# A two-layer transformer kernel whose second mixture of experts is computed by pairs of experts in halves of the rows, with the gates applied to the outputs

## What was changed

The two experts of a pair now have their first products in the two halves of TensorE's rows (64 values each; the contracted rows are made twice, once for each half), with the bias in ScalarE's relu. Their outputs go to the two halves of one bank, ScalarE takes them out with the bias added, VectorE multiplies them by the gates (spread for both experts in one product), and GpSimd sums four pairs of a chunk (VectorE for the last chunk). The bias row of ones and the product with b2 are gone. Three chunks are encoded, contracted and routed, and the first two pairs multiplied, between the steps of the last chunk's projection and normalisation. The gates are worked out for 12 tiles and then for 4, as sigmoids of the difference of the two largest logits; one copy of the turned gates is kept.

```diff
-            w11 = sb("w11", [M1 + 1, E1 * HID1], scope=a1)
+            w11 = sb("w11", [2 * M1, NP1, HID1], scope=a1)
+            for c in range(NC - 1):
+                e_ = eoT[:, c % 2, :]
+                pool.wait_ge(hh_act, NP1 * c + 2)
+                if c >= 2:
+                    pool.wait_ge(exp1_psum, 2 * (c - 1))
+                link(g.tensor_tensor(e_, ybuf1[:, c % 2, 0, :], ybuf1[:, c % 2, 1, :], ALU.add))
+                pool.wait_ge(hh_act, NP1 * c + 3)
+                link(g.tensor_tensor(e_, e_, ybuf1[:, c % 2, 2, :], ALU.add))
+                pool.wait_ge(hh_act, NP1 * (c + 1))
+                g.tensor_tensor(e_, e_, ybuf1[:, c % 2, 3, :], ALU.add).then_inc(eoT_ready, 1)
...
+            def relu1(n):
+                act.wait_ge(hh_psum, n + 1)
+                if n >= 4:
+                    act.wait_ge(yy_psum, n - 3)
+                for a in range(2):
+                    e = 2 * (n % NP1) + a
+                    a_.activation(rbuf1[:, n % 4, a, :], bank(2 * (n % 2) + a), ACT.Relu, bias=b11[:, e:e + 1])\
+                      .then_inc(relu_done, 1)
+            def leave1(n):
+                c, p = divmod(n, NP1)
+                act.wait_ge(yy_psum, n + 1)
+                if c >= 2:
+                    act.wait_ge(eoT_ready, c - 1)
+                a_.activation(ybuf1[:, c % 2, p, :], bank(4), ACT.Identity, bias=b21[:, p:p + 1]).then_inc(yo_ready, 1)
...
             def hidden1(n):
-                c, e = divmod(n, E1)
+                c, p = divmod(n, NP1)
                 if n >= 2:
-                    pe.wait_ge(relu_done, n - 1)
-                mm(bank(n % 2), w11[:, HID1 * e:HID1 * (e + 1)], contT[:, CW * c:CW * (c + 1)],
-                   start=True, stop=True).then_inc(hh_psum, 1)
+                    pe.wait_ge(relu_done, 2 * (n - 1))
+                for a in range(2):
+                    half = slice(M1 * a, M1 * (a + 1))
+                    last = mm(bank(2 * (n % 2) + a), w11[half, p, :], contT[half, CW * c:CW * (c + 1)],
+                              start=True, stop=True)
+                last.then_inc(hh_psum, 1)
             def weights1(n):
+                c, p = divmod(n, NP1)
+                pe.wait_ge(wT_ready, NC + c + 1)
+                if n:
+                    pe.wait_ge(hh_act, n)
+                else:
+                    pe.wait_ge(gate_read, 2)
+                mm(bank(5), sel1[:, 2 * p:2 * p + 2, :].rearrange("k a m -> k (a m)"), wTb[:, CW * c:CW * (c + 1)],
+                   start=True, stop=True).then_inc(wb_psum, 1)
             def output1(n):
+                c, p = divmod(n, NP1)
+                pe.wait_ge(relu_done, 2 * (n + 1))
+                if n:
+                    pe.wait_ge(yo_ready, n)
+                for a in range(2):
+                    last = mm(ps[M1 * a:M1 * (a + 1), 4, :], w21[:, 2 * p + a, :], rbuf1[:, n % 4, a, :],
+                              start=True, stop=True)
                 last.then_inc(yy_psum, 1)
...
-            for n in range(E1):
-                hidden1(n)
-            turn_weights(1, PARTS * E1, wpart)
+            encode(0)
+            pe.wait_ge(attended, 2)
+            aux(1, ("aoT", NC - 1), LATE1)
+            encode(1)
+            contract(0)
+            aux(1, ("out", NC - 1), LATE1)
+            encode(2)
+            contract(1)
+            route(0)
+            contract(2)
+            route(1)
+            route(2)
+            hidden1(0)
+            hidden1(1)
+            aux(1, ("lnT", NC - 1), LATE1)
+            encode(NC - 1)
+            contract(NC - 1)
+            route(NC - 1)
             pe.wait_ge(sel_ready, 1)
-            for n in range(NC * E1):
-                weights1(n)
-                if n + E1 < NC * E1:
-                    hidden1(n + E1)
-                if n % 2 and n >= 3:
-                    output1(n - 2)
+            for c in range(NC - 1):
+                turn_gates(c)
+            for n in range(NC * NP1):
+                if n + 2 < NC * NP1:
+                    hidden1(n + 2)
+                weights1(n)
+                output1(n)
+                c, p = divmod(n, NP1)
+                if n == NP1 + 1:
+                    turn_gates(NC - 1)
+                if c and p == 2:
+                    expand1(c - 1)
+                if c and p == 3:
+                    decode1(c - 1)
...
             def weigh1(n):
-                dve.wait_ge(relu_done, n + 1)
+                c, p = divmod(n, NP1)
+                dve.wait_ge(yo_ready, n + 1)
                 dve.wait_ge(wb_psum, n + 1)
-                if n >= 4:
-                    dve.wait_ge(yy_psum, (n - 4) // 2 + 1)
-                v.tensor_tensor(hbuf1[:, n % 4, :], rbuf1[:, n % E1, :], bank(2 + n % 2), ALU.mult)\
-                 .then_inc(hh_act, 1)
+                y_ = ybuf1[:, c % 2, p, :]
+                v.tensor_tensor(y_, y_, bank(5), ALU.mult).then_inc(hh_act, 1)
```

More of the change, by code:

```diff
@@ L86 @@
 HB = 3
+NP1 = E1 // 2
+LD_FFN1 = 21
 def slot_items(s):
@@ L447, in adaln_two_layers @@
         Ls = range(2)
-        ld_x = [sem(f"ld_x{c}") for c in range(NC)]
+        ld_x, ld_xrest = sem("ld_x"), sem("ld_xrest")
         ld_c, ld_mod, ld_att0, ld_out0, ld_rel, ld_att1, ld_ffn0, ld_ffn1 = (sem(n) for n in (
@@ L553, in adaln_two_layers @@
             LATE.turned[step] = NC if LATE.turned[step] else 0
+        late1 = [("aoT", NC - 1), ("out", NC - 1)] + [("ln", NC - 1, j) for j in range(3)] + [("lnT", NC - 1)]
+        LATE1 = one_bank(late1, late_psum, late_read, sum(count_use(step, 0, 0)[0] for step in late), 6)
         def bank(b):
@@ L698, in _ @@
             load(benc[:], t["L1_ffn_b_enc"].rearrange("(a p) -> p a", p=P), ld_ffn1)
[L699 to L704, removed]
+            for a in range(2):
+                load(ws2c[:, :, M1 * a:M1 * (a + 1)], t["L1_ffn_W_s2c"].rearrange("(a p) m -> p a m", p=P), ld_ffn1)
+                load(bs2c[M1 * a:M1 * (a + 1), :], t["L1_ffn_b_s2c"].rearrange("(p a) -> p a", a=1), ld_ffn1)
+            load(wr1[:], t["L1_ffn_Wr"], ld_ffn1)
+            load(br1[:], row("L1_ffn_br", E1), ld_ffn1)
+            for a in range(2):
+                load(w11[M1 * a:M1 * (a + 1), :, :], t["L1_ffn_W1"].rearrange("(n a) m h -> a m n h", a=2)[a], ld_ffn1)
+                load(b21[M1 * a:M1 * (a + 1), :], t["L1_ffn_b2"].rearrange("(n a) m -> a m n", a=2)[a], ld_ffn1)
+            load(b11[:], t["L1_ffn_b1"].rearrange("e h -> h e"), ld_ffn1)
             load(w21[:], t["L1_ffn_W2"].rearrange("e h m -> h e m"), ld_ffn1)
[L706 to L707 removed]
             for a in range(2):
@@ L938, in _ @@
                 general1()
+            pool.wait_ge(ld_ffn1, 16 * LD_FFN1)
+            pool.wait_ge(xn_ready, 4 * NC)
+            link(g.tensor_tensor(lngr[:], lngr[:], rows[:, 1, 1, :], ALU.mult))
+            link(g.tensor_tensor(lnbr[:], lnbr[:], rows[:, 1, 1, :], ALU.mult))
+            g.tensor_tensor(x[:], x[:], lnbr[:].unsqueeze(1).to_broadcast([P, NT, D]), ALU.add).then_inc(xb_ready, 1)
+            for c in range(NC - 1):
[8 more added lines that the diff above has]
+                g.tensor_tensor(e_, e_, ybuf1[:, c % 2, 3, :], ALU.add).then_inc(eoT_ready, 1)
         @block.scalar
@@ L1079, in _, with encoded @@
             attend(1)
-            act.wait_ge(ld_ffn1, 16 * 19)
-            for c in range(NC):
+            act.wait_ge(ld_ffn1, 16 * LD_FFN1)
+            def encoded(c):
                 for a in range(2):
@@ L1086, in _, with contracted, shares @@
                         act.wait_ge(cont_psum, c - 1)
[L1087 to L1096, removed]
+                    a_.activation(sp_e[:, c % 2, a, :], bank(enc_bank(c, a)), ACT.Sigmoid, bias=benc[:, a:a + 1])\
+                      .then_inc(enc_act, 1)
+            def contracted(c):
+                act.wait_ge(cont_psum, c + 1)
+                a_.activation(contT[:, CW * c:CW * (c + 1)], bank(4), ACT.Identity, bias=bs2c[:, 0:1])\
+                  .then_inc(cont_ready, 1)
+            def shares(i):
+                act.wait_ge(gate_d, NC + i + 1)
+                lo, hi = GATES1[i]
+                a_.activation(gsm[:, lo:hi, 3], gsm[:, lo:hi, 0], ACT.Sigmoid)
+                a_.activation(gsm[:, lo:hi, 2], gsm[:, lo:hi, 0], ACT.Sigmoid, scale=-1.0).then_inc(gate_e, 1)
+            def relu1(n):
[6 more added lines that the diff above has]
+                      .then_inc(relu_done, 1)
             def squash1(c):
+                if c == 0:
+                    act.wait_ge(cont_psum, NC)
                 for a in range(2):
@@ L1102, in squash1 @@
                         act.wait_ge(dec_psum, c - 1)
-                    nc.scalar.activation(sp_e[:, c % 2, a, :], bank(6 + a), ACT.Sigmoid, bias=bc2s[:, a:a + 1])\
+                    a_.activation(sp_e[:, c % 2, a, :], bank(6 + a), ACT.Sigmoid, bias=bc2s[:, a:a + 1])\
                       .then_inc(exp1_act, 1)
[L1106 to L1110, removed]
-            for n in range(E1):
-                relu1(n)
-            for n in range(NC * E1):
```

(170 more changed lines are left out.)

102 lines of the change are left out of this document (44 added, 58 removed).

## The program it belongs to

```python
spikes_enc = sigmoid(x @ W_enc + b_enc)            # 128 -> 256
cont = spikes_enc @ W_s2c + b_s2c                  # 256 -> 64
probs = softmax(cont @ Wr + br)                    # 8 experts
topk_w, topk_idx = top_k(probs, 2)
topk_w = topk_w / topk_w.sum(-1)
gate = sum(one_hot(topk_idx, 8) * topk_w)
h = relu(einsum('tm,emh->eth', cont, W1) + b1)     # 64 -> 128, each expert
y = einsum('eth,ehm->etm', h, W2) + b2             # 128 -> 64, each expert
expert_out = einsum('etm,te->tm', y, gate)
spikes_moe = sigmoid(expert_out @ W_c2s + b_c2s)   # 64 -> 256
decoded = spikes_moe @ W_dec + b_dec               # 256 -> 128
return layernorm(decoded, ln_g, ln_b)              # then scaled and added to x
```

## Where the time went without the edit

| What | Value |
|---|---|
| median time of three runs | 1487.35 us (1486.84 to 1490.75) |
| span of the profiled execution | 1484.3 us |
| busy over the span: TensorE / ScalarE / VectorE / GpSimd | 87% / 73% / 41% / 10% |
| relu, 128x512 (L1110) | 597 ns each, 32 of them |
| gate times relu, 128x512 (L2331) | 686 ns each, 32 of them |
| busy from 1330 to 1340 us: TensorE / VectorE, granted clock | 3.29 / 7.59 us, 0.50 |
| busy from 1370 to 1380 us: TensorE / VectorE, granted clock | 8.46 / 8.12 us, 0.50 |
| granted clock 1380 to 1420 / 1420 to 1440 / 1440 to 1460 us | 0.50 / 0.93 / 0.84 |
| last decode (L1625) on the chain of waits | 1464.14 us, 1.98 us long |

### Profiler output for the unedited kernel

One profiled execution on the slowest core, in us unless ns is written; L12 is line 12 of the kernel. 1 busy time (PEld: TensorE's weight loads), 2 busy tenths in 40 slices (PEclk: granted clock), 3 DMA queues, 4 the chain that ended last, 5 costly groups with the idle time before them and its releaser, 6 DMA issues.

```text
span 1484.3 us, 21235 instructions
## 1 busy us (share of the span) xinstructions
PE 1293.2 (87%) x8454; PEld 471.9 (32%) x8459; DVE 615.0 (41%) x1533; ACT 1078.9 (73%) x1006; POOL 148.8 (10%) x163
## 2 busy tenths in 40 slices
PE   5799999999999978888876788999999999978996
PEld 4222222232222217775453222222222222223232
DVE  6545453444345334221634566243242243224236
ACT  2499989999999974443321678999989999963131
POOL 2241000000000702561400000000000000000000
PEclk9799999999999998999987799999999999988588
DMA  2123212112421326881101000000000000000000
GB/s 64 43 76 104 59 58 57 58 58 76 136 70 47 118 79 194 275 266 56 29 1 33 0 1 0 1 2 1 1 1 1 1 1 1 1 1 2 0 0 28
DMA packets 67316, 74.26 MB, mean 50 GB/s; under 512 B 12928, under 2 KB 58715, under 8 KB 67212
## 3 DMA queue, kind: packets, MB, share of 16 engines
q1 hardware_dynamic: 58540, 44.43, 9.9%
q0 software_dynamic: 8672, 28.41, 6.0%
HBM read 63.55 MB, written 13.48 MB: 52 GB/s over the span
## 4 chain that ended last, share of the span: by engine, by line
PE 58%; ACT 15%; issue 13%; DVE 13%; DMA 1%; SPq 0%; DVEq 0%; POOL 0%; ACTq 0%; POOLq 0%
PE ps L1333 19%; ACT sb_pr L1007 13%; PE ps L1313 11%; PE ps L1472 3%; PE ps L1480 3%; PE ps L1588 2%; PE ps L1504 2%; PE ps L1227 2%; PE ps L1490 2%; DVE sb_pr L1996 2%; DVE sb_yb L1732 2%; PE ps L1609 1%; DVE ps L2003 1%; PE ps L1235 1%; DVE sb_hib L1712 1%
## 5 line engine op out<-in xcount | busy, mean ns | idle before, releaser
L1007 ACT ACTIVATE sb_pr<-ps 128x1536 f32<-128x1536 f32 (+1 forms) x684 | 934.3, 1500 | 61.3 <-PE ps L1313 52.8
L1333 PE MATMUL ps<-sb_pr,sb_vh 128*9 128x512 f32 x3072 | 409.7, 606 | 1.5 <-DVE sb_pr L1996 1.3
L1313 PE MATMUL ps<-sb_qst,sb_kst 32*128 32x512 f32 (+3 forms) x1664 | 275.6, 480 | 37.3 <-ACT sb_pr L1007 27.5
L1313 PEld LDWEIGHTS ps<-sb_qst,sb_kst 32*128 32x128 f32 x1664 | 109.6, 185 | 390.8 <-ACT sb_pr L1007 348.2
L1996 DVE TENSOR_TENSOR sb_pr<-sb_pr,sb_tb 128x1024 f32<-128x1024 f32 (+7 forms) x108 | 111.1, 1063 | 78.9 <-ACT sb_pr L1007 77.6
L1333 PE MATMUL ps<-sb_pr,sb_vlo 128*9 128x512 f32 x1024 | 135.8, 603 | 2.6 <-DVE sb_pr L1996 2.4
L1313 PE MATMUL ps<-sb_qst,sb_kB 32*128 32x512 f32 (+3 forms) x576 | 103.9, 470 | 22.9 <-ACT sb_pr L1007 22.4
L2003 DVE TENSOR_TENSOR ps<-ps,sb_dtri 128x384 f32<-128x384 f32 (+2 forms) x128 | 52.1, 430 | 114.6 <-PE ps L1313 114.6
L1058 ACT ACTIVATE sb_hb<-ps,sb_wring 128x128 f32<-128x128 f32 x184 | 52.5, 369 | 59.7 <-PE ps L1472 59.7
L1313 PEld LDWEIGHTS ps<-sb_qst,sb_kB 32*128 32x128 f32 x576 | 41.2, 186 | 154.5 <-ACT sb_pr L1007 138.2
L2009 DVE COPY sb_ot<-ps 128x512 f32<-128x512 f32 x32 | 22.1, 690 | 157.1 <-PE ps L1333 157.1
(11 more groups left out here) (308 smaller groups left out, 1119.9 us busy)
## 6 DMA issues: line engine op xcount, KB each, us to landing
sb_tb<-relrows SPq DMA_DIRECT2D x32, 768.0 KB
wcat<-in_L_ffn_W_dram SPq DMA_DIRECT2D x16, 256.0 KB, 7.1
hs<-sb_zrow SPq DMA_DIRECT2D x1, 2944.0 KB, 16.0
ys<-sb_ysb SPq DMA_DIRECT2D x46, 64.0 KB
sb_hsb<-hs SPq DMA_DIRECT2D x10, 256.0 KB, 5.7
sb_x<-in_L_attn_x_dram SPq DMA_DIRECT2D x4, 256.0 KB, 5.3
sb_w<-in_L_ffn_sW_dram SPq DMA_DIRECT2D x4, 256.0 KB
out_dram<-sb_fo SPq DMA_DIRECT2D x4, 256.0 KB, 2.3
```

The source lines that it names most:

```text
L1007: a_.activation(probs(L, lo, hi), ps[:, b:b + hi - lo, :], ACT.Exp).then_inc(exp_done[L], 1)
L1313: last = mm(ps[:, n % (SL * SLOTS), lo:hi], keys(v, g)[part, P * kb:P * (kb + 1)], qst[part, b % 2, v, lo:hi], start=True, stop=True)
L1333: last = mm(ps[32 * h:32 * h + VM, 6 + b % 2, :], v_[:, kb, GH * g + h, 0:VM], probs(L, GH * t + h, GH * t + h + 1)[:, 0, :], start=(kb == ...
```

## Timing with the edit

Change in run time: -3.4%.

The changed kernel takes 1436.78 us (median of four runs, 1433.14 to 1441.35) against 1488.55 us before (1486.84 to 1490.75): a ratio of 0.9658, 95% interval 0.9637 to 0.9679, so 51.8 us less. The ratio of a later kernel is to runs of the kernel before on its own chip; executions of one kernel can differ by the clock that they were granted, and where they spread by it, all of them are told.

The account below looks back on a forecast made before the run. TensorE was taken to bound the loop, a serial VectorE and TensorE chain the stretch ahead. Loop start near 1356 us, pairs 48 or 71, expansion and decoding 10 or 17, tail 18: ends near 1433 or 1463; predicted 1449, range 1431 to 1468.

Parts of the forecast that it names:

- The stretch ahead of the loop: From the attention's last copy to the loop's first product: 28 us of TensorE plus 4 us for gates, gaining 17 us.
- A pair of experts: In the loop: 3.0 us a pair at the high clock, 4.45 at the low one; sixteen pairs 48 or 71 us.
- the hidden products would run side by side in halves of the rows: In the loop: with one gate product, TensorE's work per pair falls from 3.75 to 2.4 us (high clock), 7.0 to 4.45 (low).
- Which clock the loop would get: In the loop: not derivable, more of the high clock expected; span ends near 1433 us at high, 1463 at low.
- the middle of both ends: Whole kernel: the middle of the high-clock and low-clock ends, 38 us gained, 1449 us.
- Expansion and decoding of three chunks: In the loop, on top of the pairs: they add 10 us at the high clock or 17 at the low one.
- What follows the last output: At the kernel's end: some 18 us remain after the last output, 20.5 before the change.
- The way to a slower kernel: In the loop: hidden products not side by side, single banks serialising at low clock, 8.0 us a pair, ending near 1520; slower 0.02.

## Afterwards

### Why the prediction was right in its direction and too small in its size

Forecast were 1449 us, 1431 to 1468; measured were 1436.78. The gain was 51.8 us where 38 were forecast.

The main cause of the measured outcome: the second feed-forward's loop takes 56.9 us instead of 90.3. Some 23 of these 33 us are TensorE's clock, and some 10 the shorter work in the loop. The old loop spent its first 47 us at 1.2 GHz. With filler products that kept the old kernel at the high clock there, it took 1469.23 us and its profiled span fell by 17.9 us, with 5.3 us of filler in it; without the filler its loop would have taken 67.2 us, by subtraction. What each part of the shorter work gives (one gate product for two, side by side hidden products, no biases' product) no run separates. The second cause is the stretch ahead of the loop, 17.2 us shorter. There, three chunks are encoded while the last one is still being normalised. With that work put back behind the last normalisation the new kernel took 1447.83 us, 11 us more, and its loop stayed as it was.

- The stretch ahead of the loop was forecast as 28 us of TensorE and 4 to turn the gates, a start near 1356 us. It took 31.9 us. The first gate product came at 1357.76, as the attention before it had ended 1.45 us later. This step held.
- A pair of experts was forecast at 3.0 us at the high clock, since the two single banks put 1.6 us of ScalarE and VectorE between one output and the next gate product, and at 4.45 us at the low one. Measured were 3.04 and 4.44. This step held.
- That the hidden products would run side by side in halves of the rows held: a pair took 1.06 us, and 1.91 when both were put in the same half. The Trainium skill, in "TensorEngine Tiling (Array Packing)", section "Theoretical Speedup", gives up to 2x for a dimension of at most 64; here the contraction is 64 long, and 1.91 to 1.06 is 1.8x. But at the high clock this made a pair of experts shorter by only 0.2 us, since the wait for the gates' bank hides the rest.
- Which clock the loop would get was left open, and the middle of both ends taken: this is the step that failed, a term mis-sized by about 12 us. The high clock for the whole loop had been worked out to end near 1433 us; the profiled run ended at 1435.6, with 44.7 us of its 56.9 us loop at 1.00. A hint stood in the profile before: the clock was at 0.50 from 1380 to 1420 us with TensorE fully busy, through hidden products of 65 rows, gate products of 24 and outputs of 64 columns, and rose at the first expansion, of 128 rows and 128 columns. After the wait ahead of the encoding, whose products are of 128 rows and 128 columns as well, it was back within some 4 us: 0.53 from 1337.8 to 1342 us and 1.00 from there to 1350.
- Expansion and decoding of three chunks were put on top of the pairs, at 10 us. At the high clock a pair with one of them took 4.36 us, only 1.3 more than one without, since it lies in TensorE's wait for the gates' bank, and the third decode came behind the last output. So at the high clock the five in the loop add some 7 us. That this and the next item nearly cancel is luck.
- What follows the last output was forecast at 18 us and took 20.9. The last decode ran at the low clock, 3.80 us where 1.98 had been usual at the high one, and the last expansion took 2.41 us where it had taken 1.91, and VectorE's steps of an earlier chunk, 1.3 us, stood ahead of the last sum. Together these are 3.6 us, somewhat more than the 2.9 missed.
- The way to a slower kernel, with the hidden products in series at the low clock, didn't come. With both in the same half of the rows (so that each pair used its first expert's hidden weights twice) the kernel took 1459.78 us, with six pairs of 6.14 us at the low clock; even this is well below the kernel before.

What the clock depends on was tried on the old kernel, whose loop has a wait of TensorE ahead of it and in it products of 65 and 24 rows and outputs of 128 rows into 64 columns. With the wait filled, the clock was still high at the loop's start but fell within 5 us, and 1484.16 us was hardly a gain. With five products of 128 rows and 128 columns added in the loop and the wait left open it was back at 1402 us instead of 1420, and the kernel took 1481.67 us. With five products of 65 rows in the same places it stayed at 0.50 to the first expansion, and the kernel took 1497.77 us, 16 us more for the same count of added products. So the old loop's own products didn't bring the clock back for tens of us, and fuller ones did. Nor did its own products always keep it: in the old kernel it fell at 1437.6 us, and in the one with five full products at 1415.4 us, with TensorE busy without a break ahead of both. Ahead of the low start of either loop TensorE had waited. The Trainium skill, in "TensorE: Matmul & The Clock Gate", section "What's actually happening", has it that "the default state is throttled, and activity releases the throttle". The new kernel agrees with it where TensorE waits: it was busy for 2.80 of 5.40 us ahead of the loop, and the loop began at 0.51. But being busy wasn't enough in the old one, with 41.08 of 41.08 us busy at 0.50; here the measurement decides.

What is argued and not shown: that the new loop leaves the low clock within 4.6 us because the two halves of the rows work at once. It fits the kernel with the three chunks' work put back, whose loop also began low and was high 4.4 us after its first gate product, and the run with both products in the same half, which stayed low for its first six pairs. But that run is also busier; its clock came back ahead of the first expansion, so without any product of 128 rows and 128 columns in the loop; and one of its four executions, at 1441.08 us with a mean clock of 0.953, can hardly have had that low stretch. What decides between the two courses in such a kernel stays open.

### What to carry to other kernels

Read the granted clock of every stretch beside the length of its matmuls: in a loop of products that use a part of TensorE's rows or columns the clock stayed at half for 47 us here, after a wait, though the engine was fully busy. What shortens or packs those products is worth more there: 1.7 us a pair for the halves of the rows, against 0.2 at the high clock. Where a single bank serialises the engines of a loop, take its cycle from the hand-overs (here 3.04 us against 2.4 us of TensorE) and put independent work into the hole. When a chain of small steps on another engine stands ahead of a loop, look for work of earlier chunks that is already free to run beside it; here this alone was worth 11 us.

### What the runs showed of the hardware that was not expected

Adding work can make a kernel faster: five products of 128 rows and 128 columns that nothing reads took the old kernel from 1489.93 to 1481.67 us (ratio 0.9950 [0.9922, 0.9977]), and with the wait ahead of the loop filled too to 1469.23 us. The clock can fall with TensorE busy without a break: in the old kernel it did at 1437.6 us. The same program can take two courses: with five added products of 65 rows and the wait filled, four executions took 1466.90 to 1469.62 us with a mean granted clock of 0.953 to 0.955, and five took 1492.28 to 1500.25 us at 0.929 to 0.937. The addition of a row to 16 tiles of x took GpSimd 4.5 us and VectorE 2.3 us; on GpSimd it lay beside other work.
